# Last stage of a graph stack: the second relu ahead of the 100-row statistics, and GpSimd's output operations without their wait for VectorE

## What was changed

In DVE's step the relu of the second half goes from behind the 100-row statistics (`STQ`, `MVQ`) to ahead of them, right after `xq` is formed. In GpSimd's step the wait of the two output operations for `c_yq` (DVE's `apply_q` of the same step, which comes behind its additions), or in step 2 for `c_add` (the additions), goes away. They still wait for `c_rs` (the powers of their own block) and for the stores that free `YO`.

```diff
@@ GpSimd, step_c
                 if has(1):
 
                     wait_apart(pool, c_rs, k)
-                    if has(3):
-                        pool.wait_ge(c_yq, k - 2)
-                    elif has(2):
-                        pool.wait_ge(c_add, (k - 1) * len(ADDS))
                     if k >= 3:
                         pool.wait_ge(c_out[(k + 1) % 2], 32 * ((k - 1) // 2))
@@ VectorE, step_c
                     nc.vector.tensor_tensor(xq[0:QN, :], bank[4][0:QN, :], X3Q[(k - 2) % 4][0:QN, :], ALU.add)\
                       .then_inc(c_xq, 1)
+                if has(0):
+                    dve.wait_ge(c_h[1], k + 1)
+                    if k == 0:
+                        dve.wait_ge(b_fl, GROUPS)
+                    for g in range(NG):
+                        last = nc.vector.tensor_scalar(grp(HID[1], g), by_group(6, g),
+                                                       b1T[:, g * HC + 1:g * HC + 2], 0.0, ALU.add, ALU.max)
+                    last.then_inc(c_rh[1], 1)
+                if has(2):
                     wait_apart(dve, c_xq, k - 1)
                     for i in range(QUADS):
                         last = nc.vector.bn_stats(STQ[0:QN, 6 * i:6 * i + 6], xq[0:QN, i * D:(i + 1) * D])
@@
                     last.then_inc(c_mvq, 1)
-                if has(0):
-                    dve.wait_ge(c_h[1], k + 1)
-                    if k == 0:
-                        dve.wait_ge(b_fl, GROUPS)
-                    for g in range(NG):
-                        last = nc.vector.tensor_scalar(grp(HID[1], g), by_group(6, g),
-                                                       b1T[:, g * HC + 1:g * HC + 2], 0.0, ALU.add, ALU.max)
-                    last.then_inc(c_rh[1], 1)
                 if has(0):
                     dve.wait_ge(c_t, k + 1)
```

## What the kernel has to compute

```python
for g, idx_list in enumerate(GROUPS):          # 25, 9, 7, 6 and 6 nodes
    h = _graph_conv(x[:, idx, :], adj_g, W1[g], b1[g])      # 128 -> 256, relu(normalized adj @ (x @ W1) + b1)
    out_g = _graph_conv(h, adj_g, W2[g], b2[g])             # 256 -> 128, relu
    fused = fused.at[:, idx, :].add(norm_w[g] * out_g)
x = _layernorm(x + fused)
```

## The kernel as it stood

| | |
|---|---|
| median of 3 runs | 1061.8 us (1059.76 to 1062.33) |
| profiled execution | 1064.78 us, span 1063.0 us |
| busy PE / DVE / ACT / POOL, of the span | 92% / 82% / 75% / 76% |
| last stage, steps without the overlap | a step each 12.7 us; `tt` (L1191) starts at 1006.36, 1019.06, 1031.76, 1044.45 us |

### Its profile

One profiled execution on the slowest core, in us unless ns is written; L12 is line 12 of the kernel. 1 busy time (PEld: TensorE's weight loads), 2 busy tenths in 40 slices (PEclk: granted clock), 3 DMA queues, 4 the chain that ended last, 5 costly groups with the idle time before them and its releaser, 6 DMA issues.

```text
span 1063.0 us, 20028 instructions
## 1 busy us (share of the span) xinstructions
PE 973.7 (92%) x6010; PEld 594.7 (56%) x6010; DVE 870.7 (82%) x2447; ACT 799.0 (75%) x1375; POOL 804.9 (76%) x879
## 2 busy tenths in 40 slices
PE   3599999649999999999999999999999999997794
PEld 2499999625555555545555554554555555476673
DVE  4689999837788898898898789789889878868785
ACT  1268888638788888888879878888888877854674
POOL 5479899725568788797788788879878878787564
PEclk9599999969999999999999999999999999988897
DMA  5136343053454436446436444543643643321333
GB/s 126 40 109 134 108 113 100 1 119 80 62 106 82 80 71 108 80 60 120 80 61 115 84 71 89 90 80 70 110 81 60 126 73 73 70 52 47 88 91 91
DMA packets 294983, 90.48 MB, mean 85 GB/s; under 512 B 222291, under 2 KB 294764, under 8 KB 294892
## 3 DMA queue, kind: packets, MB, share of 16 engines
q1 hardware_dynamic: 294892, 89.39, 41.4%
HBM read 28.58 MB, written 8.81 MB: 35 GB/s over the span
## 4 chain that ended last, share of the span: by engine, by line
PE 66%; DVE 21%; issue 4%; POOL 4%; DMA 2%; ACT 2%; SPq 1%; DVEq 0%; POOLq 0%; ACTq 0%
PE psum L1275 18%; PE psum L1280 18%; PE psum L1276 18%; PE psum L1304 6%; DVE st L889 4%; DVE x L900 3%; PE psum L1382 2%; DVE mv L893 2%; DVE stc L1155 2%; DVE ws L1036 2%; DVE ws L1026 1%; PE psum L1231 1%; DVE ot L1144 1%; POOL zh L661 1%; DVE hid L1185 1%
## 5 line engine op out<-in xcount | busy, mean ns | idle before, releaser
L661 POOL TENSOR_TENSOR zh<-zw,ht 128x512 f32<-128x512 f32 x160 | 203.1, 1269 | 47.2 <-ACT zw L824 46.2
L620 POOL TENSOR_TENSOR htp<-ht,htp 128x512 f16<-128x512 f32 x128 | 148.1, 1157 | 68.6 <-ACT htp L785 68.6
L1275 PE MATMUL psum<-htp,wh_hi 128*128 128x512 f16 x480 | 182.9, 381 | 18.6 <-DMA htp<-hxp 18.6
L1280 PE MATMUL psum<-htp,wh_hi 128*128 128x512 f16 x480 | 182.5, 380 | 0.0
L1276 PE MATMUL psum<-htp,wh_lo 128*128 128x512 f16 x480 | 182.5, 380 | 0.0
L1276 PE MATMUL psum<-pth,wx_lo 128*128 128x512 f16 x480 | 182.0, 379 | 0.0
L1280 PE MATMUL psum<-ptl,wx_hi 128*128 128x512 f16 x480 | 182.0, 379 | 0.0
L1275 PE MATMUL psum<-pth,wx_hi 128*128 128x512 f16 x480 | 182.0, 379 | 0.0
L1082 DVE SCALAR_TENSOR_TENSOR rt<-psum,bhn,rt 128x512 f32<-128x512 f32 x160 | 120.1, 751 | 63.3 <-ACT rt L797 60.3
L824 ACT ACTIVATE zw<-psum,brz,unscale 128x512 f32<-128x512 f32 x160 | 124.0, 775 | 53.2 <-PE psum L1280 53.2
L1108 DVE SCALAR_TENSOR_TENSOR ptl<-psum,pth 128x512 f16<-128x512 f32 x160 | 110.6, 691 | 38.8 <-ACT pth L767 38.6
(11 more groups left out here) (170 smaller groups left out, 1920.6 us busy)
## 6 DMA issues: line engine op xcount, KB each, us to landing
adj<-in_adj_dram SPq DMA_DIRECT2D x32, 256.0 KB, 3.1
x<-in_x_dram SPq DMA_DIRECT2D x32, 256.0 KB, 3.5
adjr<-in_adj_dram SPq DMA_DIRECT2D x32, 256.0 KB, 3.1
out_dram<-yo SPq DMA_DIRECT2D x8, 768.0 KB
hnp<-htp SPq DMA_TRANSPOSE x128, 3.1
out_dram<-xq SPq DMA_DIRECT2D x32, 50.0 KB
v<-in_L_gnn_W_dram SPq DMA_DIRECT2D x2, 640.0 KB, 7.4
x3q<-x SPq DMA_DIRECT2D x16, 50.0 KB
```

Of the source, the lines that this page charges most:

```text
L620: nc.gpsimd.tensor_tensor(HT_LO[s % 2], HT[s][:, :], HT_HI[s % 2], ALU.subtract).then_inc(b_htl, 1)
L661: nc.gpsimd.tensor_tensor(ZH[s % 2][:, :], ZW[s % 2][:, :], HT[s][:, :], ALU.mult).then_inc(b_zh, 1)
L1275: mm(dst, w_h[:, col:col + P], h[:, :], start=start, stop=False)
L1280: return mm(dst, w_h[:, col:col + P], lo[:, :], start=False, stop=stop)
```

## On the chip

Run time went up by 0.83%.

The changed kernel takes 1069.94 us (median of 4 runs, 1067.43 to 1071.67), the kernel before it on the same chip 1060.8 us (1059.76 to 1062.33). The ratio is 1.0083, 95% interval 1.0056 to 1.011: slower by about 9 us. The profiled execution took 1067.43 us, span 1065.6 us.

What follows compares the result with a forecast made beforehand. The prediction took VectorE's chain to bind in the last stage: 1061.8 less 5.5 us for the relu's move plus 14 us for held additions, about 1070 us, range 1055 to 1075.

Steps and rivals of the forecast that it cites:

- the relu's new place: Last stage: second relu starts right after the first half began, saving 1.1 us in each of about five steps, 5.5 in all.
- GpSimd's power on the 100 rows: Steady step: the power ends 2.7 us after the relu, so the additions and the two output operations coincide.
- the additions alone: VectorE's seven additions, 1.19 us when alone, were expected to meet GpSimd's two output operations of 1.90 us.
- 3.3 us of hold a step: Steps 5 to 8: two output operations in the way of VectorE's additions cost 3.3 us more a step.
- 14 us in total: Steps 4 to 8: added time on VectorE's chain, 1.2 us in step 4 and 3.3 us in steps 5 to 8.
- VectorE's chain: Last stage: all 14 us fall on this chain, which then binds; GpSimd's earlier end returns nothing.
- other side: Additions slip through ahead of or between output operations; only 1.1 us a step gained, about 1056 us; chance of faster 0.2.

## Afterwards

### Why the prediction came out as it did

The main cause: without its wait, GpSimd's two output operations of 1.90 us run while VectorE is at a 16-element product and its seven additions, and each holds one VectorE operation until it ends. The product took 1.96 us instead of 0.17 and the additions 2.87 us instead of 1.19, on the chain that sets a step. With the relu moved but the wait kept, the kernel took 1056.64 us beside 1061.66 us before; with the wait gone as well, 1069.94 us.

- The prediction said that the relu's new place takes a wait of 1.1 us out of a step, 5.5 us in about five steps. Shown: with the relu alone moved, a steady step fell from 12.70 to 11.61 us, steps 4 to 7 together by 4.6 us in the traces, and the kernel by 5.0 us.
- It said that GpSimd's power on the 100 rows would end 2.7 us after the relu, because the statistics that the power needs now end later, and that the output operations would then meet the additions. The relu ended at 1012.66, the power at 1015.29, 2.6 us later, and the output operation started at 1015.26 beside VectorE's product. (Neighbouring records overlap by some hundredths.) The reason given does not carry it: counted from the start of VectorE's `xq`, the 100 rows, the power ended after 4.72 us before and after 4.79 us with the change, since GpSimd was busy with the reciprocal deviation of the 128 rows until 1013.96, when the statistics had just ended (1013.93). What moved is VectorE, whose copy of the second inner product came 4.2 us after that start instead of 5.5.
- It named the additions alone as what is held. That step missed an operation: the first to be held is the product of mean and reciprocal deviation just ahead of them, with 1.8 of the 3.5 us that the two operations take longer. It also reads two small tensors from SBUF. The sum did not suffer, as VectorE is released by the end of GpSimd's second operation whichever operations are held: with the wait taken away and the relu left in its place, the product lost only 0.4 us and the step was as long, 14.76 us.
- It estimated 3.3 us of hold a step. Steady steps took 14.83 us with the hold and 11.61 us with the relu alone moved: 3.2 us.
- Its 14 us in total, 1.2 us in step 4 and 3.3 us in each of steps 5 to 8, came out at 13.3 us (1069.94 less 1056.64). Against the trace with the relu alone moved, and by the ends of the additions, step 4 lost 0.8 us, step 5 lost 3.5, steps 6 to 8 lost 3.2 each, and the stretch behind the last additions was 0.8 us shorter. In step 7 the second inner product took 5.08 us instead of 3.41, at a granted clock of 0.67 (a mean of the levels 1.2 and 2.4 GHz); the additions behind it were held until GpSimd was done in any case, so this cost nothing.
- It put the loss on VectorE's chain, which would bind. The step is a loop over both engines: GpSimd works 8.4 us without a pause, up to the end of its second output operation, which releases VectorE, and then waits 6.4 us for VectorE's 128-row statistics, 14.83 us in all.
- Its other side, additions that slip through between GpSimd's operations, did not come about: one addition of about 0.2 us passes in the gap, and the next stands for 1.95 us.

With the wait taken away alone the kernel took 1071.1 us: the wait removed is the whole loss. A steady step was then the same loop over both engines; the relu is not in it, so its gain of 1.1 us a step is lost in a hold of 3.2 us a step instead of 2.1. With one of the two output operations left out the step was 13.13 us, 1.7 us less than with both, and the kernel took 1061.68 us.

The Trainium skill, "SBUF — State Buffer", section "Who interferes with whom", says that a VectorE instruction with two SBUF inputs contends with a GpSimd instruction that reads SBUF, and that the port pair which they share is an exclusive lock. The traces agree: 1.96 us for a product that takes 0.17 us alone, beside an operation of 1.90 us.

### What to carry to other kernels

Before a wait between GpSimd and VectorE is taken away, list what VectorE does at the time to which GpSimd's work moves: beside the batch-norm statistics two operations of 1.90 us cost VectorE nothing here, beside two-input products and additions or an SBUF-to-SBUF normalization over 3 us. Idle time of GpSimd (3.9 us a step here) is no reserve if its work then falls on such operations. Parts of one change are worth measuring apart: the relu's move alone makes 0.56% and was hidden under a loss of 1.3%.

### What the runs showed that was not expected

- The normalization of the 100 rows (`tensor_scalar`, one input tensor in SBUF) is held as well: with GpSimd waiting for the additions only, its four operations took 4.42 us instead of 1.12, and the kernel 1074.98 us (in its trace the slower TensorE clock adds 1.7 us to each of three steps). So a wait for the normalization was needed, and one for the additions would not have served. The Trainium skill, "SBUF — State Buffer", section "Who interferes with whom", lists `tensor_scalar` among the operations that can enter a mode with two ports and then can contend with GpSimd, when their operands meet the conditions of that mode. The trace agrees that it is held, 2.05 us for an operation that takes 0.34 us alone; which mode it ran in, the trace does not show.
- GpSimd seems to be held a little too, by what VectorE has already begun: its first output operation, started at 1024.78 beside a normalization already under way, took 2.04 us in every steady step of that run instead of 1.90. No run isolates this.
- After some waits of TensorE ahead of the second inner product the granted clock was lower, after others as long it was not. After 3.15 us of waiting, with GpSimd waiting for the additions only, the product took 5.07 us at 0.67 in one step and 3.41 us at 1.00 in another; after 1.99 us, in the changed kernel, likewise 5.08 us (0.67) and 3.41 us (1.00). The clock 1.00 is 2.4 GHz, and 0.67 is a mean of a stretch partly at 1.2 GHz. The wait alone does not decide it, and no run here isolates what does.
